# Two middle stages of a token tower, rebuilt in tiles of eight sequences

## The chip, the cores and the metric

One core of a Trainium2 chip runs the whole program, all in float32 but a few bfloat16 products. The metric is device microseconds of one execution, as the median of several. TensorE (PE, with its weight loads PEld), VectorE (DVE), ScalarE (ACT), GpSimd (POOL) and SyncE (SP) each work through a queue of their own in order, and wait for one another by semaphores.

## The reference, cut to what matters

A residual `h` of 128 sequences by 128 tokens by 64 features passes through eight blocks, each of which adds to it a function of its layer norm. Blocks five and six are the ones touched here.

```python
def _L2_attn_ref(x, Wq, bq, Wk, bk, Wv, bv, beta):       # x = layernorm(h)
    Q, K, V = (einsum('bsd,ed->bse', x, W) + b for W, b in ((Wq, bq), (Wk, bk), (Wv, bv)))
    attn = einsum('bse,bte->bst', Q, K) / 8
    absdiff = abs(idx[:, None] - idx[None, :])
    bias = sum(beta[n] * cos(2 * pi * absdiff / T) for n, T in enumerate((24.0, 720.0)))
    return einsum('bst,bte->bse', softmax(attn + bias), V)

def _L2_ffn_ref(x, route_id, Wi, bi, Wr, br, Ws, bs, Wo, bo):
    h = relu(x @ Wi.T + bi)                              # 64 -> 128
    for l in range(2):                                   # each sequence pair has one expert of 16
        h = relu(h @ Ws[l] + bs[l] + h @ Wr[l, route].T + br[l, route] + h)
    return h @ Wo.T + bo                                 # 128 -> 64
```

## The kernel before

`build` (L2828) runs the blocks one after the other; each is a function with one block of code per engine, and a barrier stands between two of them. `h` stays in SBUF with the token on the partition and (sequence, feature) along the free axis, so a tile of `G = 4` sequences is 128x256. Blocks A to D already use tiles of `W = 8` sequences (128x512), laid out by `sweep_wide` (L660): three slots unrolled, a hardware loop over two slots, three unrolled.

**Periodic attention (E, `periodic_attention`, L1488)** has 32 tiles of four sequences. `in_order` (L92) interleaves pieces of tiles at different distances, on each engine in a written order. For a tile, VectorE takes the layer norm's statistics (`norm_stats`, L149) with GpSimd's power for the inverse root (L1584); TensorE transposes pairs of sequences (L1617) and ScalarE copies both halves of the pair to 64 partitions (L1594), with a 65th row of ones that carries the biases. TensorE makes v (L1624), q and k (L1627, L1629, one product of 512 columns each with 64 outputs) and scores (L1636), four sequences one after the other, each from 64 or 65 rows. VectorE adds the table of cosines (`E_bias`, L1557), takes the maximum (L1559), subtracts (L1562); ScalarE takes the exponential (L1605); TensorE transposes it (L1643), VectorE copies (L1567), TensorE multiplies with v and a column of ones (L1651), and VectorE divides by that column's result and adds to `h` (L1572 to L1575). The order on TensorE is that of its last line:

```python
in_order(pe, [(3, values), (1, turn), (2, scores), (1, project), (2, turn_e)], TILES)
```

**Routed layers (F, `routed_mlp`, L1677)** have 32 tiles of four sequences in `pipeline` (L70). At the start VectorE adds the identity to the shared matrix and that sum to all 16 experts of both layers (L1712 to L1716), so that a layer is one product. GpSimd copies the two experts of a tile, 128x258 each, into `chosen` (`choose`, L1750), which waits until ScalarE has done the second layer two tiles back, `wait_reuse(pool, deep_ready[NL - 1], n - 1)`. TensorE makes the entry (L1798), two layers of two 256-column products (L1811) and the exit (L1819); ScalarE applies the relu with the expert's bias (L1777); VectorE adds the exit's result and its bias to `h` (L1732, L1734).

The weights of both stages are held back and loaded during the second block; the program waits for them (`await_loads`) before E.

## Time and profile before

| | us |
|---|---|
| median of 3 runs (lowest, highest) | 5227.87 (5219.52, 5228.60) |
| profiled execution, its own time | 5222.49 |
| its span, first to last instruction | 5220.8 |
| busy: PE / DVE / ACT / POOL | 4350.3 / 3439.4 / 2879.0 / 2475.9 |
| mean granted TensorE clock | 0.899 of 2.4 GHz |

The busy times are means over stages with different limits, so a stage is read for itself: its stretch of the span, one tile of its timeline, and what its engines waited for. A row of grouped instructions gives their line, engine, operation, output and inputs with shapes, the count, the busy time and the mean of one, and the idle time just before them with what ended it. In a timeline a row has its start, its length, and in brackets the idle time before. A float32 product runs as two instructions, so x8 is four products; a transpose is one.

### The profile page before, as it was taken

How to read it: one execution, taken by the hardware profiler on the slowest of the kernel's cores; microseconds unless marked ns; L12 is line 12 of the kernel's file. 1: busy time of each engine (PE TensorE's matmuls, PEld its weight loads, DVE VectorE, ACT ScalarE, POOL GpSimd, SP SyncE). 2: the span in 40 equal slices, each digit the busy share in tenths (PEclk: the TensorE clock that was granted, in tenths of full speed). 3: DMA queues.
4: the chain of work that ended last, by engine and by line, in shares of the span. 5: the costliest groups of instructions: out<-in, count | busy, mean ns of one | idle time of the engine just before them, and what ended most of it. 6: DMA issues, size and time to landing. Idle time of an engine off the chain costs nothing. (4 is left out here: it accounts for less than half of the span.)

```text
span 5220.8 us, 83491 instructions
## 1 busy us (share of the span) xinstructions
PE 4350.3 (83%) x27226; PEld 2114.1 (40%) x27226; DVE 3439.4 (66%) x4741; ACT 2879.0 (55%) x4602; POOL 2475.9 (47%) x2175
## 2 busy tenths in 40 slices
PE   6787888788887988997768888888888888888697
PEld 3466222355554222555543333333333333333232
DVE  3433666577776776555437888888888888887432
ACT  2322545466664444111437777777777777776354
POOL 7411000255554111000217888888888888888200
PEclk9898999899999999555878999999999999999799
DMA  3000100000000000000002333333333333333001
GB/s 75 13 1 4 26 0 0 5 2 2 2 2 1 1 0 0 0 0 0 0 17 98 130 131 132 133 131 130 130 130 130 130 130 130 131 133 134 0 0 32
DMA packets 78248, 292.64 MB, mean 56 GB/s; under 512 B 36529, under 2 KB 40956, under 8 KB 45180
## 3 DMA queue, kind: packets, MB, share of 16 engines
q1 hardware_dynamic: 73980, 286.05, 15.4%
q0 software_dynamic: 4096, 4.20, 0.4%
q8 instruction: 120, 1.97, 0.2%
q14 instruction: 52, 0.43, 0.0%
HBM read 283.92 MB, written 6.29 MB: 56 GB/s over the span
## 5 line engine op out<-in xcount | busy, mean ns | idle before, releaser
L2154 POOL TENSOR_TENSOR G_state<-G_state,G_c_wide 128x512 f32<-128x512 f32 x1024 | 1294.3, 1281 | 367.5 <-DVE G_state L2065 357.9
L2065 DVE TENSOR_TENSOR_SCAN G_state<-G_decay_ps,G_drive 128x512 f32<-128x512 f32 x1024 | 1201.1, 1208 | 141.0 <-ACT G_decay_ps L2243 140.8
L2394 PE MATMUL G_y_ps<-G_state,ident 128*128 128x512 f32 x2048 | 1086.5, 637 | 17.7 <-DVE G_mixed L2048 17.2
L2255 ACT COPY G_drive<-G_drive_ps 128x512 f32<-128x512 f32 x1024 | 597.3, 584 | 188.2 <-PE G_drive_ps L2384 106.0
L2394 PEld LDWEIGHTS G_y_ps<-G_state,ident 128*128 128x128 f32 x2048 | 342.7, 194 | 446.7 <-issue 323.4
L2384 PE MATMUL G_drive_ps<-G_diag,G_duT 32*128 32x256 f32 x4096 | 326.3, 437 | 175.8 <-ACT G_drive L2255 172.9
L2243 ACT ACTIVATE G_decay_ps<-G_dt,G_af 128x508 f32<-128x508 f32 x512 | 351.4, 686 | 87.7 <-DVE G_state L2065 84.9
L2243 ACT ACTIVATE G_decay_ps<-G_dt,G_ab 128x508 f32<-128x508 f32 x512 | 354.4, 692 | 72.0 <-DVE G_state L2065 72.0
L2384 PEld LDWEIGHTS G_drive_ps<-G_diag,G_duT 32*128 32x128 f32 x4096 | 202.8, 202 | 389.9 <-ACT G_drive L2255 372.7
L1216 POOL TENSOR_TENSOR C_e<-C_e 128x512 f32<-128x512 f32 x128 | 162.2, 1267 | 284.4 <-ACT C_e L1276 284.4
L859 DVE TENSOR_TENSOR L0m_hid<-L0m_hid,L0m_cw_ps 128x1024 f32<-128x1024 f32 x128 | 156.2, 1220 | 138.0 <-PE L0m_cw_ps L998 109.2
L1282 ACT COPY C_eT<-C_eT_ps 128x512 f32<-128x512 f32 x256 | 150.8, 589 | 152.6 <-PE C_eT_ps L1355 152.6
L1355 PE MATMUL C_eT_ps<-ident,C_e 128*128 128x128 f32 x1024 | 167.3, 286 | 74.0 <-ACT C_eT L1282 74.0
L939 ACT ACTIVATE L1m_hid<-L1m_hid_ps,L_ffn_b 128x1024 f32<-128x1024 f32 x128 | 142.5, 1114 | 156.1 <-PE L1m_hid_ps L976 156.0
L939 ACT ACTIVATE L0m_hid<-L0m_hid_ps,L_ffn_b 128x1024 f32<-128x1024 f32 x128 | 142.4, 1113 | 147.2 <-PE L0m_hid_ps L976 146.9
L859 DVE TENSOR_TENSOR L1m_hid<-L1m_hid,L1m_cw_ps 128x1024 f32<-128x1024 f32 x128 | 156.2, 1220 | 99.6 <-PE L1m_cw_ps L998 92.4
L2673 DVE TENSOR_TENSOR H_two<-H_two,H_w_pair 128x1024 f32<-128x1024 f32 x64 | 78.5, 1226 | 194.0 <-ACT H_two L2702 194.0
L1584 POOL TENSOR_TENSOR E_rstd<-E_var,neg_half 128x4 f32<-128x4 f32 x32 | 32.2, 1006 | 357.9 <-DVE E_var L157 357.9
L892 POOL TENSOR_TENSOR L0m_rstd<-L0m_var,neg_half 128x8 f32<-128x8 f32 x16 | 26.2, 1636 | 370.4 <-DVE L0m_var L783 370.4
L1146 DVE TENSOR_REDUCE C_top<-C_s_ps 128x8 f32<-128x1024 f32 x128 | 156.3, 1221 | 58.2 <-PE C_s_ps L1344 58.2
L1150 DVE TENSOR_TENSOR C_e<-C_s_ps,C_top 128x1024 f32<-128x1024 f32 x128 | 156.8, 1225 | 21.7 <-DVE C_top L1146 18.1
L1355 PEld LDWEIGHTS C_eT_ps<-ident,C_e 128*128 128x128 f32 x1024 | 107.5, 141 | 146.2 <-ACT C_eT L1282 100.7
(434 smaller groups left out, 8601.2 us busy)
## 6 DMA issues: line engine op xcount, KB each, us to landing
G_c_wide<-G_c_rows SPq DMA_DIRECT2D x256, 1024.0 KB, 4.7
h<-in_positions_dram SPq DMA_DIRECT2D x1, 4096.0 KB, 12.6
out_dram<-h SPq DMA_DIRECT2D x1, 4096.0 KB, 20.7
As_rows<-in_L_tok_W_dram,A_ids POOLq DMA_INDIRECT x128, 2.5
G_c_rows<-G_low SPq DMA_DIRECT2D x64, 32.0 KB, 4.5
L_ffn_w<-in_L_ffn_W_dram SPq DMA_DIRECT2D x6, 256.0 KB
C_alibi<-in_alibi_dram SPq DMA_DIRECT2D x1, 464.0 KB, 3.1
H_w<-in_L_ffn_W_dram SPq DMA_DIRECT2D x2, 128.0 KB
```

The source lines that it names most:

```text
L859: nc.vector.tensor_tensor(hid[:, e % 4, :, :], hid[:, e % 4, :, :], cw_ps[:, :, :], ALU.mult).then_inc(gated, 1)
L939: nc.scalar.activation(hid[:, e % 4, :, :], hid_ps[:, e % 2, :, :], ACT.Gelu, bias=b1[:, e:e + 1]).then_inc(hid_ready, 1)
L1146: nc.vector.tensor_reduce(top[:, r, :, :], s_ps[:, :, r, :, :], X, ALU.max).then_inc(top_ready, 1)
L1150: nc.vector.tensor_tensor(e[:, q % 2, r, :, :, :], s_ps[:, :, r, :, :], bc(top[:, r, :, :], T), ALU.subtract).then_inc(shifted, 1)
L1216: nc.gpsimd.tensor_tensor(e64[:, :, :, :], e[:, q % 2, r, :, :, 0:64], e[:, q % 2, r, :, :, 64:128], ALU.add).then_inc(e64_ready, 1)
L1355: ins = nc.tensor.transpose(eT_ps[:, j, :], e[:, q % 2, r, j, u, :], ident[:, :])
L2065: nc.vector.tensor_tensor_scan(state[:, slot % RING, :], decay_ps[:, slot % 2, :, :].rearrange("p g t -> p (g t)"), drive[:, slot // HALF ...
L2154: nc.gpsimd.tensor_tensor(here, here, c_wide[:, slot // QUAD % 2, slot % QUAD, :], ALU.mult).then_inc(weighted, 1)
L2243: nc.scalar.activation(decay_ps[:, slot % 2, :, 1:], dt[:, k * (1 + p), :].rearrange("p (g t) -> p g t", g=G)[:, :, 1:], ACT.Exp, scale=S[ ...
L2255: nc.scalar.copy(dst, src).then_inc(drive_copied, 1)
L2384: ins = nc.tensor.matmul(drive_ps[:, b, (g % 2) * HALF * BLK:(g % 2 + 1) * HALF * BLK], duT[rows, k, g, :], diag[rows, k, g, side * HALF:( ...
L2394: nc.tensor.matmul(y_ps[:, :], ident[:, :], state[:, slot % RING, :], start=(s == 0), stop=(s == NST - 1)).then_inc(summed, 1)
```

## The change

E: the tile has eight sequences; the transposed pair keeps its 128 partitions, so that the even sequences lie on rows 0 to 63 and the odd ones on 64 to 127, and weights lie twice, on both halves. q, k, v and scores are made by pairs of products, one on each half. The table of cosines becomes a product of rank four, cos(a - b) = cos a cos b + sin a sin b for two periods, which TensorE puts under the scores: VectorE's addition of the bias goes. The biases of q and k go into the emptying copies, that of v is added at the end by GpSimd, which also adds to `h`. ScalarE takes over the square, the emptying of v and the copy of the transposed weights. One PSUM tile (`ring_ps`) holds in turn the transposed x, q and k, and v. F gets the same tiles of eight sequences and four experts, the same division of the norm, and its bias `bo` on GpSimd. The sums of expert and shared matrices are formed on GpSimd, in slot 0 of E (`mix_experts`). Both stages use `sweep_wide`, 16 slots.

E, the table and VectorE:

E, the table and VectorE:

E, the table and VectorE:

```diff
+    token = np.arange(T, dtype=np.float64)
+    waves = np.zeros((2, D, NS, T))
+    for n, period in enumerate(PERIODS):
+        waves[:, 2 * n, n] = np.cos(2.0 * np.pi * token / period)
+        waves[:, 2 * n + 1, n] = np.sin(2.0 * np.pi * token / period)
...
+                def center(n):
...
+                    nc.vector.scalar_tensor_tensor(out=xc[:, :, :], in0=bc(total[:, :], D), scalar=-1.0 / D, in1=x,
+                                                   op0=ALU.mult, op1=ALU.add).then_inc(xc_ready, 1)
...
+                def variance(n):
+                    dve.wait_ge(sq_ready, n + 1)
+                    nc.vector.tensor_reduce(total[:, :], sq[:, :, :], X, ALU.add).then_inc(summed, 1)
+                    dve.wait_ge(summed, n + 1)
+                    nc.vector.tensor_scalar(var[:, :], total[:, :], 1.0 / D, EPS, ALU.mult, ALU.add).then_inc(var_ready, 1)
...
+                def scaled(n):
...
+                    wait_reuse(dve, turned, n)
+                    nc.vector.tensor_tensor(xn[:, :, :], xc[:, :, :], bc(rstd[:, :], D), ALU.mult).then_inc(xn_ready, 1)
+                def empty_k(n, p):
...
+                    nc.vector.tensor_scalar(kT[:, p, :, :], ring_ps[:, 1, :, :], S["E_bk"][:, 0:1], None, ALU.add).then_inc(k_emptied, 1)
...
+                def shift(n, p):
...
+                    nc.vector.tensor_reduce(top[:, :, :], s_ps[:, :, :, :], X, ALU.max).then_inc(top_ready, 1)
...
+                    nc.vector.tensor_tensor(e[:, p, :, :, :], s_ps[:, :, :, :], bc(top[:, :, :], T), ALU.subtract).then_inc(shifted, 1)
...
+                def weigh(r, n, p):
...
+                    if r == 0:
+                        wait_reuse(dve, h_done, n - 1)
...
+                    nc.vector.tensor_tensor(dst, o_ps[:, r, :, 0:D], bc(rsum[:, r, :], D), ALU.mult).then_inc(o_done, 1)
+                def slot(_, n, p):
+                    if isinstance(n, int) and n == -1:
+                        center(0)
+                        variance(0)
+                        scaled(0)
+                    if inside(n):
+                        shift(n, p)
+                    if inside(n + 2):
+                        center(n + 2)
+                    if inside(n - 1):
+                        weigh(0, n - 1, 1 - p)
+                    if inside(n + 1):
+                        empty_k(n + 1, 1 - p)
+                    if inside(n - 1):
+                        weigh(1, n - 1, 1 - p)
+                    if inside(n + 2):
+                        variance(n + 2)
+                        scaled(n + 2)
```

E, GpSimd and ScalarE:

```diff
+                def add(n, p):
+                    pool.wait_ge(o_done, 2 * n + 2)
+                    nc.gpsimd.tensor_tensor(o[:, p, :, :], o[:, p, :, :], mid(S["E_bv"][:, :], W), ALU.add).then_inc(bv_done, 1)
+                    pool.wait_ge(bv_done, n + 1)
+                    hn = h[:, bass.ds(n * W, W), :]
+                    nc.gpsimd.tensor_tensor(hn, hn, o[:, p, :, :], ALU.add).then_inc(h_done, 1)
...
+                def slot(_, n, p):
+                    if isinstance(n, int) and n == -1:
+                        power(0)
+                    if inside(n + 2):
+                        power(n + 2)
+                    if isinstance(n, int) and n == 0:
+                        mix_experts(nc, S, pool, mixed)
+                    if inside(n - 1):
+                        add(n - 1, 1 - p)
...
+                def square(n):
+                    act.wait_ge(xc_ready, n + 1)
+                    wait_reuse(act, summed, n)
+                    nc.scalar.activation(sq[:, :, :], xc[:, :, :], ACT.Square).then_inc(sq_ready, 1)
...
+                def copy_x(n):
+                    act.wait_ge(turned, n + 1)
+                    wait_reuse(act, v_filled, n)
+                    nc.scalar.copy(xT[:, :, :], ring_ps[:, 0, :, :]).then_inc(xT_ready, 1)
...
+                    nc.scalar.activation(qT[:, p, :, :], ring_ps[:, 0, :, :], ACT.Identity, bias=bq[:, 0:1], scale=SCALE).then_inc(q_emptied, 1)
...
+                def empty_v(n, p):
+                    act.wait_ge(v_filled, n + 1)
+                    wait_reuse(act, o_ready, 2 * n - 2)
+                    nc.scalar.copy(v[:, p, :, :, 0:D], ring_ps[:, :, :, 0:D]).then_inc(v_emptied, 1)
...
+                def slot(_, n, p):
+                    if isinstance(n, int) and n == -1:
+                        square(0)
+                    if inside(n - 1):
+                        copy_eT(0, n - 1)
+                    if inside(n + 1):
+                        copy_x(n + 1)
+                    if inside(n - 1):
+                        copy_eT(1, n - 1)
+                    if inside(n + 1):
+                        empty_q(n + 1, 1 - p)
+                    if inside(n):
+                        exponential(n, p)
+                    if inside(n + 1):
+                        empty_v(n + 1, 1 - p)
+                    if inside(n + 2):
+                        square(n + 2)
```

E, TensorE:

```diff
+                    wait_reuse(pe, v_emptied, n)
+                    for q in range(PAIRS):
+                        ins = nc.tensor.transpose(ring_ps[:, 0, q, :], xn[:, 2 * q:2 * q + 2, :].rearrange("p g d -> p (g d)"), ident[:, :])
+                    ins.then_inc(turned, 1)
+                def queries_keys(n):
+                    if isinstance(n, int):
+                        pe.wait_ge(xT_ready, n + 1)
+                    for k in range(2):
+                        for r in range(2):
+                            half = slice(r * D, (r + 1) * D)
+                            ins = nc.tensor.matmul(ring_ps[half, k, :, :], S["E_w" + "qk"[k]][half, :], xT[half, :, :], start=True, stop=True)
+                    ins.then_inc(qk_filled, 1)
+                def values_in(n):
+                    pe.wait_ge(q_emptied, n + 1)
+                    pe.wait_ge(k_emptied, n + 1)
+                    for q in range(PAIRS):
+                        for r in range(2):
+                            half = slice(r * D, (r + 1) * D)
+                            ins = nc.tensor.matmul(ring_ps[:, r, q, 0:D], xT[half, q, :], S["E_wv"][half, :], start=True, stop=True)
+                    ins.then_inc(v_filled, 1)
                 def scores(n, p):
+                    pe.wait_ge(q_emptied, n + 1)
+                    pe.wait_ge(k_emptied, n + 1)
+                    wait_reuse(pe, shifted, n)
+                    for r in range(2):
+                        half = slice(r * D, (r + 1) * D)
+                        nc.tensor.matmul(s_ps[:, r, :, :], weighted[half, 1, :], mid(waves[half, :], PAIRS), start=True, stop=False)
+                    for q in range(PAIRS):
+                        for r in range(2):
+                            half = slice(r * D, (r + 1) * D)
+                            ins = nc.tensor.matmul(s_ps[:, r, q, :], qT[half, p, q, :], kT[half, p, q, :], start=False, stop=(q == PAIRS - 1))
                     ins.then_inc(s_ready, 1)
...
+                def slot(_, n, p):
+                    if inside(n):
+                        scores(n, p)
+                    if inside(n - 1):
+                        turn_e(n - 1, 1 - p)
+                    if inside(n + 1):
+                        turn(n + 1)
+                    if inside(n - 1):
+                        values(0, n - 1, 1 - p)
+                    if inside(n + 1):
+                        queries_keys(n + 1)
+                    if inside(n - 1):
+                        values(1, n - 1, 1 - p)
+                    if inside(n + 1):
+                        values_in(n + 1)
```

F, the sums, and the order on GpSimd, ScalarE and TensorE:

```diff
+def mix_experts(nc, S, pool, mixed):
+    ws, mix = S["F_ws"], S["F_mix"]
+    for l in range(NL):
+        nc.gpsimd.tensor_tensor(ws[:, l, :], ws[:, l, :], S["ident"][:, :], ALU.add).then_inc(mixed, 1)
+    pool.wait_ge(mixed, NL)
+    for l in range(NL):
+        nc.gpsimd.tensor_tensor(mix[:, l, :, 0:HID], mix[:, l, :, 0:HID], mid(ws[:, l, :], NR), ALU.add).then_inc(mixed, 1)
+        nc.gpsimd.tensor_tensor(mix[:, l, :, HID], S["F_br"][:, l, :], S["F_bs"][:, l:l + 1].to_broadcast([HID, NR]), ALU.add).then_inc(mixed, 1)
...
+                def slot(_, n, p):
+                    if isinstance(n, int) and n == -1:
+                        center(0)
+                        variance(0)
+                        scaled(0)
+                    if inside(n + 2):
+                        center(n + 2)
+                    if inside(n - 1):
+                        output(n - 1)
+                    if inside(n + 2):
+                        variance(n + 2)
+                        scaled(n + 2)
...
+                    wait_reuse(pool, second_ready, n - 1)
+                    for q in range(PAIRS):
+                        expert = nc.gpsimd.value_load(S["F_route"][0:1, bass.ds(n * PAIRS + q, 1)], min_val=0, max_val=NR - 1)
+                        ins = nc.gpsimd.tensor_copy(chosen[:, p, q, :, :], mix[:, :, bass.ds(expert, 1), :].rearrange("p l a j -> p l (a j)"))
                     ins.then_inc(chosen_ready, 1)
...
+                def slot(_, n, p):
+                    if isinstance(n, int) and n == -1:
+                        power(0)
+                    if inside(n + 1):
+                        choose(n + 1, 1 - p)
+                    if inside(n + 2):
+                        power(n + 2)
+                    if inside(n - 1):
+                        add_bo(n - 1)
...
+                def slot(_, n, p):
+                    if isinstance(n, int) and n == -1:
+                        square(0)
+                    if inside(n):
+                        first(n, p)
+                    if inside(n + 1):
+                        copy_x(n + 1)
+                    if inside(n + 2):
+                        square(n + 2)
+                    if inside(n + 1):
+                        entry(n + 1)
+                    if inside(n):
+                        second(n, p)
...
+                    for r in range(2):
+                        half = slice(r * D, (r + 1) * D)
+                        ins = nc.tensor.matmul(hid_ps[:, r, :, :], S["F_wi"][half, :], xT[half, :, :], start=True, stop=True)
...
+                def slot(_, n, p):
+                    if inside(n):
+                        first(n, p)
+                    if inside(n + 1):
+                        turn(n + 1)
+                    if inside(n - 1):
+                        last(n - 1)
+                    if inside(n + 1):
+                        entry(n + 1)
+                    if inside(n):
+                        second(n, p)
```

## Rows read from the trace of the kernel before

**Rows 1.** Busy time by stretch: the two stages, then the other attention.

```profile
core 0: us, PE busy (x) PEld busy (x) DVE busy (x) ACT busy (x) POOL busy (x), PEclk, DMA share, GB/s
2070.33:2460.20 389.87, 350.87 (x1088) 224.88 (x1088) 222.57 (x484) 63.77 (x129) 32.20 (x32) 0.50 0.00 0
2460.20:2700.28 240.08, 163.60 (x640) 118.91 (x640) 107.34 (x263) 92.00 (x224) 58.27 (x96) 0.79 0.00 0
988.00:1640.00 652.00, 545.59 (x7496) 343.16 (x7492) 465.72 (x584) 414.19 (x662) 357.31 (x404) 1.00 0.01 2
```

**Rows 2.** Timeline of E, TensorE: one tile from transposes to transposes.

```profile
2232.59 1.12 PE L1643 MATMUL E_eT_ps<-ident,E_e 128*128 128x128 f32 x4
...
2244.40 0.90 PE L1643 MATMUL E_eT_ps<-ident,E_e 128*128 128x128 f32 x3
```

**Rows 3.** Waits in F, 2485 to 2690 us: who waited for whom, total, times, longest.

```profile
PE F_deep_ps L1811 <- POOL F_chosen L1750: 58.0, 30, 3.1
```

**Rows 4.** Groups of instructions, VectorE: busy and mean ns, idle before.

```profile
L1150 DVE TENSOR_TENSOR C_e<-C_s_ps,C_top 128x1024 f32<-128x1024 f32 x128 | 156.8, 1225 | 21.7 <-DVE C_top L1146 18.1 <-PE C_eT_ps L1355 2.5
L1146 DVE TENSOR_REDUCE C_top<-C_s_ps 128x8 f32<-128x1024 f32 x128 | 156.3, 1221 | 58.2 <-PE C_s_ps L1344 58.2
...
L1573 DVE TENSOR_TENSOR E_o<-E_o_ps,E_rsum 128x256 f32<-128x256 f32 x32 | 13.6, 425 | 1.1
...
L772 DVE SCALAR_TENSOR_TENSOR L1m_xc<-L1m_total,h 128x512 f32<-128x512 f32 x16 | 11.1, 692 | 0.6
...
L1572 DVE RECIPROCAL E_rsum<-E_o_ps 128x4 f32<-128x4 f32 x32 | 5.9, 183 | 67.9 <-PE E_o_ps L1651 67.9
L1715 DVE TENSOR_TENSOR F_mix<-F_mix,F_ws 128x2048 f32<-128x2048 f32 x2 | 4.6, 2290 | 0.0
```

**Rows 5.** Groups of instructions, ScalarE.

```profile
L939 ACT ACTIVATE L1m_hid<-L1m_hid_ps,L_ffn_b 128x1024 f32<-128x1024 f32 x128 | 142.5, 1114 | 156.1 <-PE L1m_hid_ps L976 156.0
L1276 ACT ACTIVATE C_e<-C_e 128x1024 f32<-128x1024 f32 x128 | 136.4, 1066 | 30.3 <-DVE C_e L1150 28.7
...
L1265 ACT COPY C_v<-C_ring_ps 128x512 f32<-128x512 f32 x64 | 34.4, 589 | 16.9 <-PE C_ring_ps L1409 16.9
```

**Rows 6.** Groups of instructions, GpSimd.

```profile
L1205 POOL TENSOR_TENSOR C_rstd<-C_var,neg_half 128x8 f32<-128x8 f32 x16 | 26.3, 1646 | 87.1 <-DVE C_var L1135 87.1
L1750 POOL COPY F_chosen<-F_mix 128x258 f32 x64 | 26.2, 410 | 144.9 <-ACT F_deep L1777 134.5 <-issue 10.4
...
L1210 POOL TENSOR_TENSOR h<-h,C_bo 128x512 f32<-128x512 f32 x4 | 5.1, 1268 | 10.0 <-DVE h L1197 8.1 <-DVE h L1185 1.9
```

**Rows 7.** Timeline, stretches at the full clock: bursts of TensorE, one of ScalarE.

```profile
1014.22 1.16 PE L1377 MATMUL C_eT_ps<-ident,C_wide 128*128 128x128 f32 x8 [0.32 <-ACT C_eT L1282]
1015.31 1.14 PE L1409 MATMUL C_ring_ps<-C_wv,C_xT 64*128 64x256 f32 x8
...
1647.23 1.94 PE L1420 MATMUL C_ring_ps<-C_on,C_wo 128*64 128x512 f32 x8
...
2057.52 1.02 PE L976 MATMUL L1m_hid_ps<-L1m_xT,L_ffn_w 64*128 64x512 f32 x4
...
2597.48 1.13 PE L1811 MATMUL F_deep_ps<-F_hid,F_chosen 128*128 128x256 f32 x4 [1.81 <-POOL F_chosen L1750]
...
2599.31 1.00 PE L1819 MATMUL F_y_ps<-F_wo,F_deep 128*128 128x64 f32 x8
2599.57 1.68 ACT L1777 ACTIVATE F_deep<-F_deep_ps,F_chosen 128x256 f32<-128x256 f32 x4 [2.87 <-PE F_deep_ps L1811]
```

**Rows 8.** Timeline of the scan stage: a scaling alone, then beside GpSimd's work.

```profile
2713.71 0.43 DVE L2007 TENSOR_TENSOR G_xn<-G_xc,G_rstd 128x256 f32<-128x256 f32 x1 [1.12 <-POOL G_rstd L2117]
...
2776.86 1.49 DVE L2007 TENSOR_TENSOR G_xn<-G_xc,G_rstd 128x256 f32<-128x256 f32 x1
...
2776.81 2.67 POOL L2154 TENSOR_TENSOR G_state<-G_state,G_c_wide 128x512 f32<-128x512 f32 x2
```

**Rows 9.** Instructions on a weight tile of F: the load's issue, ns and us.

```profile
L2816 SPq DMA_DIRECT2D F_ws<-in_L_ffn_Ws_dram x1: 3587/3587/3587, 546.1 to 546.1; - x1
```

**Rows 10.** Groups of instructions, TensorE: transposes in the other attention.

```profile
L1355 PE MATMUL C_eT_ps<-ident,C_e 128*128 128x128 f32 x1024 | 167.3, 286 | 74.0 <-ACT C_eT L1282 74.0
```

More of the change, by code:

```diff
@@ L1588, in _ @@
+                sweep_wide(pool, slot, 1)
             @block.scalar
             def _(act):
[L1590 to L1596 removed]
@@ L1755, in _ @@
+                sweep_wide(pool, slot, 1)
             @block.scalar
             def _(act):
[L1757 to L1763 removed]
@@ L1782, in _, with square, copy_x @@
-                pipeline(act, [None, turned, first, layer(0), layer(1), None], TILES)
+                def square(n):
+                    act.wait_ge(xc_ready, n + 1)
+                    wait_reuse(act, summed, n)
+                    nc.scalar.activation(sq[:, :, :], xc[:, :, :], ACT.Square).then_inc(sq_ready, 1)
+                def copy_x(n):
+                    act.wait_ge(turned, n + 1)
+                    wait_reuse(act, hid_filled, n)
+                    nc.scalar.copy(xT[:, :, :], xT_ps[:, :, :]).then_inc(xT_ready, 1)
@@ new lines, in second @@
+                def second(n, p):
+                    act.wait_ge(second_filled, n + 1)
+                    wait_reuse(act, y_ready, n)
+                    for q in range(PAIRS):
+                        ins = nc.scalar.activation(deep[:, 1, q, :], deep_ps[:, 1, q, :], ACT.Relu, bias=chosen[:, p, q, 1, HID:HID + 1])
+                    ins.then_inc(second_ready, 1)
+                def slot(_, n, p):
[11 more added lines that the diff above has]
+                        second(n, p)
@@ L1795, in first, with entry @@
-                def first(n, p):
+                    for q in range(PAIRS):
+                        ins = nc.tensor.transpose(xT_ps[:, q, :], xn[:, 2 * q:2 * q + 2, :].rearrange("p g d -> p (g d)"), ident[:, :])
+                    ins.then_inc(turned, 1)
+                def entry(n):
                     pe.wait_ge(xT_ready, n + 1)
                     wait_reuse(pe, hid_ready, n)
-                    nc.tensor.matmul(hid_ps[:, :], S["F_wi"][:, :], xT[:, p, :], start=True, stop=True).then_inc(hid_ps_ready, 1)
@@ L1815, in last @@
-                def last(n, p):
-                    pe.wait_ge(deep_ready[NL - 1], n + 1)
-                    wait_reuse(pe, y_used, 2 * n)
-                    for g in range(G):
-                        ins = nc.tensor.matmul(y_ps[:, g, :], deep[:, NL - 1, g * P:(g + 1) * P], S["F_wo"][:, :], start=True, stop=True)
-                    ins.then_inc(y_ready, 1)
-                pipeline(pe, [None, turn, first, layer(0), layer(1), last], TILES)
+                    for r in range(2):
+                        half = slice(r * D, (r + 1) * D)
+                        ins = nc.tensor.matmul(hid_ps[:, r, :, :], S["F_wi"][half, :], xT[half, :, :], start=True, stop=True)
@@ new lines, in entry, with first @@
+                    ins.then_inc(hid_filled, 1)
+                def first(n, p):
+                    pe.wait_ge(chosen_ready, n + 1)
+                    pe.wait_ge(hid_ready, n + 1)
+                    wait_reuse(pe, first_ready, n)
+                    for q in range(PAIRS):
+                        ins = nc.tensor.matmul(deep_ps[:, 0, q, :].rearrange("p (r t) -> p r t", r=2), chosen[:, p, q, 0, 0:HID], hid[:, :, q, :],
+                                               start=True, stop=True)
+                    ins.then_inc(first_filled, 1)
@@ new lines, in second, with last @@
+                def second(n, p):
+                    pe.wait_ge(first_ready, n + 1)
+                    wait_reuse(pe, second_ready, n)
+                    for q in range(PAIRS):
+                        ins = nc.tensor.matmul(deep_ps[:, 1, q, :], chosen[:, p, q, 1, 0:HID], deep[:, 0, q, :], start=True, stop=True)
+                    ins.then_inc(second_filled, 1)
+                def last(n):
+                    pe.wait_ge(second_ready, n + 1)
+                    wait_reuse(pe, y_used, n)
+                    for q in range(PAIRS):
+                        for r in range(2):
+                            ins = nc.tensor.matmul(y_ps[:, 2 * q + r, :], deep[:, 1, q, r * P:(r + 1) * P], S["F_wo"][:, :], start=True, stop=True)
+                    ins.then_inc(y_ready, 1)
```

329 lines of the change are left out of this document (128 added, 201 removed).

## The prediction

> **What bounds the kernel now.** I read the busy time by stretches first, to cut out the two stages that the change rebuilds; then the timeline of one tile of each, for what ends last there; then the grouped rows of other stages that already work in tiles of 8 sequences, because they hold the new instructions in the new shapes.
>
> The periodic attention ("E") runs from 2070.33 to 2460.20 us and the routed layers ("F") from there to 2700.28: 389.9 and 240.1 us, 630 of the span's 5220.8 [rows 1]. Nothing else is edited, so all that can change lies there. In E the reader is to see TensorE busy for 350.9 of 389.9 us at a granted clock of 0.50, the lower of its two levels (1.2 GHz). One tile of four sequences takes 2244.40 - 2232.59 = 11.81 us from transposes to transposes [rows 2], and 32 of them make 378 us: E is a TensorE queue at half speed. VectorE (222.6 us) has room. F is different: TensorE is busy 163.6 of 240.1 us at 0.79, and waits 58.0 us in 30 tiles for the expert matrices that GpSimd copies [rows 1, 3]. GpSimd itself waited 134.5 us until ScalarE was done with the layer before [rows 6]. F is a ring of waits of 7.1 to 7.5 us per four sequences.
>
> **The change part by part.** Both stages now make 16 slots of eight sequences, and every engine has its order written out. I price a slot by the longest chain that closes on itself.
>
> E, the chain. VectorE's queue runs: maximum and subtraction (1.22 + 1.23, from PSUM), centring of tile n+2 (0.69 + 0.69), the first half's reciprocal and scaling (0.18 + 0.43), the copy of k (priced as 0.69), and, when ScalarE has squared, the variance (0.69 + 0.18) [rows 4]. Then it stands waiting for GpSimd's power, 1.65 us for eight columns [rows 6], and scales (0.69). What is new is that the squaring sits behind ScalarE's emptying of v, that behind TensorE's v products, and these behind VectorE's copy of k. So k copy, v products, two ScalarE passes (0.59 each [rows 5]), variance, power and scaling come one after the other, and the next tile's maximum is queued behind them on VectorE. The v products are 16 instructions of 64 rows; eight such of 256 columns took 1.14 us side by side, eight of 64 columns with all rows 1.00 us, or 2.0 less the overlap for 16 [rows 7]: bounds 0.6 and 1.7, I take 1.1. The scaling also meets GpSimd's addition, which starts as soon as the power is done: in the scan stage the same pair made a scaling of 0.43 us last 1.49, while GpSimd's row covered it [rows 8], so 1.06 more; ends 0 and 1.27. Sum: 2.45 + 1.38 + 0.61 + 0.69 + 1.1 + 1.18 + 0.87 + 1.65 + 1.75 = 11.7, and ten hand-overs at 0.07 (L1150 lost 18.1 us in 128 of them [rows 4], unrolled code less) give 12.4 us.
>
> E, TensorE. Bias pair 1.02 (64x512 in two halves of the rows), products 1.14, transposes 1.16 + 0.6, values 2 x 1.00, q and k 1.94 (as the 128*64 products), v 1.1 [rows 7]: 8.96, or 8.2 us when each burst's last 0.1 lies under the next. That is inside the chain at the full clock. At the half clock it is 16.4 and sets the slot. The bias now costs TensorE a burst and saves VectorE a pass; it is hidden at the full clock only.
>
> E, the clock. The nearest row is F of before: there TensorE stops for about 2 us in every tile [rows 3], and the granted clock was 0.79 [rows 1], so it went up and down. The new slot of E leaves TensorE 4 us of stops, before the transposes of x (the wait for the scaling) and before the v products. I take 0.83, a little more than F had with its start and end in it: a third of the time at 1.2 GHz, 2/3 x 12.4 + 1/3 x 16.4 = 13.7 us a slot.
>
> E, sum. Before the first scores: constants 1, statistics of tile 0 5.6, and transposes, q/k, copies and v 7 (half clock at first): 14. Fifteen slots: 205.5. After the last scores: 13 (scores 2, softmax 3.5, transposes to weighing 4, two GpSimd additions 2.54, hand-overs). The expert sums, on GpSimd in slot 0: two of 128x2048 at 4 x 1.27 = 5.1 [rows 6] and small ones, 11.5 us, in a slot in which GpSimd has 13.7 - 1.65 - 2.54 = 9.5 free; behind them is queued the power of tile 3, for which VectorE waits, and VectorE's two-input operations stand while such a sum runs [rows 8]. I take 4, ends 0 and 10. With 1.3 us between the stages E takes 238, and saves 152.
>
> F. The sums (2 x 2.29 on VectorE [rows 4]) leave the start. Two rings close a slot. ScalarE's: copy 0.59, then TensorE's entry 1.02 and second layer 1.9 (two bursts of 1.13 less overlap), then ScalarE's second and first layers 1.68 each: 6.9, with hand-overs 7.2 [rows 5, 7]. TensorE's: 1.9 + 0.6 + 1.7 + 1.0 + 1.9 less overlap = 6.6, plus a wait for the scaled tile, whose power stands behind GpSimd's four copies of experts (0.41 each [rows 6], and the loading of an index ahead of each). I take 7.5. The ring of before breaks because the copy of tile n+1 starts when n-1 is done and has a whole slot. That leaves TensorE no stop of before's kind; the other attention, in tiles of eight too, ran at 1.00 [rows 1], and I price F so after its start. Lead-in 11 (statistics 5.6; transposes, copy, entry and relu 5), fifteen slots 112.5, the last tile through both layers to the addition of the bias 11, three more at the half clock, 1.4 to the next stage: 139.5, saving 100.6.
>
> At nothing: six more small loads join SP's queue at about 546 us, and E starts at 2070 [rows 9]; the two additions that leave VectorE lie beside its next slot on GpSimd, but for the 1.06 counted.
>
> Sum: 152 + 100.6 = 252.6 off the profiled execution's 5222.5 us is 4969.9. The runs' median is 5.4 above that execution, so I forecast **4975**.
>
> One rule speaks against the change. The new E moves between 128-row, 64-row and 64x64 products five times a slot. The rows show no price: a 64-row burst began at 1015.31 while the 128-row one before it ended at 1015.38 [rows 7]. The Trainium skill, "TensorEngine Tiling (Array Packing)", Key Properties, says that changing the tiling mode drains TensorE. Were a drain the 0.1 us that I took off each burst, an estimate would be 0.5 us a slot, of which the half-clock third shows: 3 us, and 4978 in place of 4975. No row bears it out, and I leave it out.
>
> **The rivals.**
> *E stays at 1.2 GHz throughout.* For it: the 389.9 us of before were all at 0.50, with TensorE busy nearly throughout [rows 1]. Against: the other attention, with its products packed in the same way, ran at 1.00 [rows 1]. Slot 16, E 16 + 240 + 15 + 1.3 = 272, saving 118: **5009**. Page rule beside it: the Trainium skill, "TensorE: Matmul & The Clock Gate", Part 4, says that the full clock does not engage for transposes, and a slot has twelve. The trace disagrees: the attention with 1536 transposes, whose first group alone is 167.3 us busy, ran at 1.00 [rows 1, 10].
> *The halves do not overlap* for these shapes. For it: no 64x64 pair on both diagonals is in the trace; against: rows and columns each do overlap [rows 7]. Then v 1.7, q and k 3.5, products 1.9, entry 1.9: the E slot grows by 1.8, F's by 0.9: 15 x 2.7 = 40, **5015**.
> *F is not at the full clock.* At the half clock its slot is 2 x 6.6 = 13.2; fifteen of them are 85 more: **5060**; a third of that if it alternates as before.
> *E is at the full clock.* Slot 12.4: 12.5 + 186 + 12 + 4 + 1.3 = 216: **4953**, and 4942 if hand-overs cost nothing.
> *Slower: the slots don't overlap.* The buffers of x, the scores and the turned weights are single; if one guard holds a tile's whole chain inside its slot, E's slot is 5.6 + 3.8 + 2.1 + 3.5 + 1.2 + 0.6 + 2.0 + 0.6 + 2.5 + 1.5 = 23.4 and F's 21 at the full clock: 16 x 44.4 = 710 against 630, **5308**. It decides from 39 us for the two slots together ((630 - 4) / 16). For it: the wait of VectorE for the power. Against: q, k, v, weights and sums are doubled, and each guard looks one or two tiles back.
>
> **How the numbers follow.** Forecast 0.56 (4958 to 4998 by itself); E at half clock 0.15; no overlap 0.09; F's clock 0.05; E at full clock 0.13; slots that don't overlap 0.02. The range of 4935 to 5025 leaves out F's clock, the last case and tails of the others, 0.17 in all. A change of 0.2% (10 us) is about what measurement can tell here. All cases but the last are faster by far: faster 0.97, same 0.01, slower 0.02.
>
> **What would show it.** In the profile after: E about 238 us long with 16 tiles 13 to 14 apart, and the clock between 0.7 and 0.9; VectorE's idle time before its scaling ended by GpSimd's power, and that scaling near 1.7 us; GpSimd's large additions near 5 us each and one long slot 1 or 2; F near 139 us with 7 to 8 us a tile at 1.00, and no more waits of TensorE for the copied experts. Wrong would be: v products over 1.7 us (no overlap), an E clock of 0.50, F below 0.95, or a stage other than these two whose length moves by over 5 us.

## The result

The rebuilt kernel takes 4971.72 us (median of 4 runs, 4967.98 to 4980.0) against 5225.98 for the kernel before beside it: a ratio of 0.9517, 95% interval 0.9501 to 0.9534, or 254 us less. The forecast was 4975. The profiled execution took 4980.0 us, with a span of 4978.2.

**The profile after, by stretches.** Columns as in [rows 1]: the two rebuilt stages, then the scan stage behind them (from its first instruction to its last product), whose code is the same; and that stage in the kernel before.

```profile
core 0: us, PE busy (x) PEld busy (x) DVE busy (x) ACT busy (x) POOL busy (x), PEclk, DMA share, GB/s
2076.08:2298.33 222.25, 167.09 (x1152) 111.65 (x1152) 128.68 (x198) 71.98 (x113) 79.54 (x54) 0.82 0.00 0
2298.33:2437.01 138.68, 117.57 (x640) 90.53 (x640) 69.80 (x96) 84.24 (x176) 74.46 (x96) 0.93 0.00 0
2437.01:4581.92 2144.91, 1872.93 (x8192) 813.67 (x8192) 1727.66 (x1688) 1565.84 (x2722) 1715.42 (x1376) 0.93 0.35 127
```

```profile
2700.28:4824.20 2123.92, 1847.86 (x8192) 810.04 (x8192) 1727.02 (x1688) 1567.35 (x2722) 1715.60 (x1376) 0.93 0.35 128
```

Against [rows 1] the periodic attention (E) fell from 389.9 to 222.3 us and the routed layers (F) from 240.1 to 138.7: 269.0 us less. The reader is to see what the other rows took back. The scan stage of before lasted 2123.9 us and is now 2144.9, 21.0 more with the same instructions, and the stages ahead of E took 2076.08 in place of 2070.33. 269.0 less 26.7 gives the 242.5 by which the two profiled executions differ, to within 0.2; by the medians 15 us of the 269 are lost outside the two stages.

**One slot of E at the full clock** (timeline: start, length, and in brackets the idle time before and what ended it):

```profile
2187.16 1.21 DVE L1569 TENSOR_REDUCE E_top<-E_s_ps 128x8 f32<-128x1024 f32 x1
...
2191.52 0.74 DVE L1565 TENSOR_SCALAR E_kT<-E_ring_ps,E_bk 128x512 f32<-128x512 f32 x1
...
2192.41 1.11 PE L1709 MATMUL E_ring_ps<-E_wv,E_xT 64*128 64x64 f32 x16 [0.45 <-DVE E_kT L1565]
...
2193.63 0.58 ACT L1651 COPY E_v<-E_ring_ps 128x512 f32<-128x512 f32 x1 [1.03 <-PE E_ring_ps L1709]
2194.11 0.63 ACT L1636 ACTIVATE E_sq<-E_xc 128x512 f32<-128x512 f32 x1
...
2194.78 0.69 DVE L1553 TENSOR_REDUCE E_total<-E_sq 128x8 f32<-128x512 f32 x1 [1.97 <-ACT E_sq L1636]
...
2195.75 1.65 POOL L1608 TENSOR_TENSOR E_rstd<-E_var,neg_half 128x8 f32<-128x8 f32 x1 [7.39 <-DVE E_var L1555]
...
2197.36 1.26 POOL L1612 TENSOR_TENSOR E_o<-E_o,E_bv 128x512 f32<-128x512 f32 x1
2197.43 1.74 DVE L1560 TENSOR_TENSOR E_xn<-E_xc,E_rstd 128x512 f32<-128x512 f32 x1 [1.76 <-POOL E_rstd L1608]
...
2199.10 1.21 DVE L1569 TENSOR_REDUCE E_top<-E_s_ps 128x8 f32<-128x1024 f32 x1
2199.23 0.66 PE L1691 MATMUL E_ring_ps<-ident,E_xn 128*128 128x128 f32 x4 [2.88 <-DVE E_xn L1560]
```

From maximum to maximum 11.94 us. Read down, each row of the chain starts within 0.3 us of the end of the one above it: copy of k, v products, emptying, squaring, variance, power, scaling. TensorE stands 2.88 us before the transposes of x, for the scaling, and the scaling lasts 1.74 us with GpSimd's addition beside it (2197.36 to 2198.62). Three of the fifteen slots are at 1.00 throughout and take 11.94 to 12.02 us; the others, but for the last, take 12.8 to 15.3.

**One slot of F** (same view):

```profile
2372.63 0.66 PE L1949 MATMUL F_xT_ps<-ident,F_xn 128*128 128x128 f32 x4 [0.51 <-DVE F_xn L1844]
...
2373.12 1.90 PE L1981 MATMUL F_y_ps<-F_wo,F_deep 128*128 128x64 f32 x16
...
2375.20 0.69 DVE L1849 TENSOR_TENSOR h<-h,F_y_ps 128x512 f32 x1 [1.30 <-PE F_y_ps L1981]
2375.80 0.68 DVE L1837 TENSOR_REDUCE F_total<-F_sq 128x8 f32<-128x512 f32 x1
...
2376.77 1.65 POOL L1870 TENSOR_TENSOR F_rstd<-F_var,neg_half 128x8 f32<-128x8 f32 x1 [1.30 <-DVE F_var L1839]
...
2378.45 1.75 DVE L1844 TENSOR_TENSOR F_xn<-F_xc,F_rstd 128x512 f32<-128x512 f32 x1 [1.76 <-POOL F_rstd L1870]
...
2380.26 0.66 PE L1949 MATMUL F_xT_ps<-ident,F_xn 128*128 128x128 f32 x4 [0.53 <-DVE F_xn L1844]
```

A ring of 7.63 us, at a granted clock of 1.00: transposes, exit, addition to h, variance, power, scaling. The waits of TensorE for copied experts [rows 3] are gone.

### The profile page after: what moved, and what is told of

Its sections match the earlier page's. It is cut to its first block and busy times, and to the rows that moved or that the text cites. A ratio compares the mean times of both kernels' runs of the same rounds, so it can differ in the third digit from the quotient of the medians.

```text
span 4978.2 us, 82280 instructions
## 1 busy us (share of the span) xinstructions
PE 4152.3 (83%) x27290; PEld 1981.6 (40%) x27290; DVE 3307.1 (66%) x4287; ACT 2877.8 (58%) x4538; POOL 2539.2 (51%) x2197
## 5 line engine op out<-in xcount | busy, mean ns | idle before, releaser
L2568 PE MATMUL G_y_ps<-G_state,ident 128*128 128x512 f32 x2048 | 1106.8, 648 | 17.7 <-DVE G_mixed L2222 17.2
L892 POOL TENSOR_TENSOR L0m_rstd<-L0m_var,neg_half 128x8 f32<-128x8 f32 x16 | 26.2, 1636 | 370.3 <-DVE L0m_var L783 370.3
L892 POOL TENSOR_TENSOR L1m_rstd<-L1m_var,neg_half 128x8 f32<-128x8 f32 x16 | 26.2, 1636 | 251.4 <-DVE L1m_var L781 251.4
```

The source lines that it names most:

```text
L2568: nc.tensor.matmul(y_ps[:, :], ident[:, :], state[:, slot % RING, :], start=(s == 0), stop=(s == NST - 1)).then_inc(summed, 1)
```

## The experiments

The time of each kernel stands against the kernel before, run beside it; the stage lengths are those of its own profile.

| run | median us | ratio, 95% interval | E us, clock | F us | scan us |
|---|---|---|---|---|---|
| new_again | 4968.2 | 0.9512 (0.9496 to 0.9528) | 224.0, 0.81 | 138.2 | 2139.0 |
| e_add_first | 4973.7 | 0.9518 (0.9502 to 0.9533) | 227.3, 0.76 | 138.2 | 2139.3 |
| e_filler | 4965.3 | 0.9505 (0.9489 to 0.9521) | 219.6, 0.87 | 139.8 | 2138.3 |
| e_diag | 4965.6 | 0.9502 (0.9486 to 0.9518) | 220.7, 0.83 | 138.2 | 2139.1 |
| e_square_first | 4928.8 | 0.9419 (0.9404 to 0.9434) | 177.1, 0.94 | 138.5 | 2141.1 |
| e_square_gate | 4909.9 | 0.9402 (0.9387 to 0.9418) | 161.9, 0.96 | 139.9 | 2132.1 |
| f_bo_late | 5018.4 | 0.9610 (0.9594 to 0.9626) | 225.5, 0.80 | 180.0 | 2133.1 |
| f_var_first | 4964.0 | 0.9499 (0.9483 to 0.9515) | 225.5, 0.80 | 132.8 | 2139.7 |
| mix_dve | 4979.3 | 0.9532 (0.9516 to 0.9548) | 225.9, 0.79 | 143.4 | 2143.0 |
| best | 4900.9 | 0.9369 (0.9357 to 0.9382) | 161.8, 0.96 | 133.9 | 2133.6 |

Four of the profiles have E as the change left it (the first one, new_again, f_bo_late, f_var_first): 222.3 to 225.5 us at 0.80 to 0.82. A difference of up to 3 us in E shows nothing. The whole times of e_add_first, e_filler, e_diag, f_var_first and mix_dve lie within 0.3% of the changed kernel's 4968 to 4972, so these are judged by their stages.

### The changed kernel again, and the scan stage

> The changed kernel once more, unedited. In its first profile the two rebuilt stages took 222.3 us (periodic attention) and 138.7 us (routed layers), 269.0 less than before, but the execution as a whole only 242.5 less: the stages ahead of them took 5.7 us more and the scan stage behind them 2144.9 in place of 2123.9, though their code is the same. Theory: the length of the scan stage depends on where in its loop the granted clock falls, which differs from execution to execution; then the two rebuilt stages repeat within 3 us and the scan stage comes out anywhere from 2124 to 2146. Rival: the changed program makes the scan stage slower for good (its place in memory, its code loading); then it is 2145 within 2 us again.

E and F repeat; the scan stage is 2139.0, between the two, as the theory has it. With the old attention and routed layers in place, an idle moment was then put ahead of the scan stage (16 fills, and 32 in old_pause2):

```diff
                 pipeline(dve, [norm, None, None, None, None, output], TILES)
+                for k in range(16):
+                    nc.vector.memset(sq[:, k % G, k // G * 4:k // G * 4 + 4], 0.0)
```

> The kernel before, with VectorE idling for about 1 us (16 tiny fills of a buffer that nobody reads) between the routed layers and the scan stage. In the profile of before the scan stage took 2123.9 us; in nine profiles of the new attention and routed layers and their variants, with the same code in it, 2132 to 2145. Theory: its length hangs on where the falls of the granted clock (31 or 32 in each of these traces) meet its loop, and so on the moment at which it starts; then at least one of the two pauses makes it 2130 or longer. Rival: the old program always has 2124; then both stay within 2122 to 2127.

> As the pause of 1 us, with 32 fills: about 2 us. Theory: the scan stage is 2130 or longer in at least one of the two. Rival: 2122 to 2127 in both.

The fills took only 0.28 and 0.67 us. The scan stage by stretches, first with the short pause, then with the long one:

```profile
2715.84:4838.84 2123.00, 1845.07 (x8192) 808.02 (x8192) 1726.63 (x1688) 1567.30 (x2722) 1715.20 (x1376) 0.94 0.35 128
```

```profile
2707.95:4858.43 2150.48, 1878.00 (x8192) 815.45 (x8192) 1695.05 (x1688) 1568.18 (x2722) 1717.14 (x1376) 0.93 0.34 126
```

The same program around the same stage gives 2123.0 and 2150.5, and the single executions took 5236.99 and 5256.69 us. So the stage gets this long without the new code too. The traces show where the time goes: the scaling of three tiles in a row, before and after.

```profile
3036.29 1.49 DVE L2007 TENSOR_TENSOR G_xn<-G_xc,G_rstd 128x256 f32<-128x256 f32 x1
...
3101.12 1.49 DVE L2007 TENSOR_TENSOR G_xn<-G_xc,G_rstd 128x256 f32<-128x256 f32 x1
...
3166.01 1.48 DVE L2007 TENSOR_TENSOR G_xn<-G_xc,G_rstd 128x256 f32<-128x256 f32 x1
```

```profile
2909.69 1.49 DVE L2181 TENSOR_TENSOR G_xn<-G_xc,G_rstd 128x256 f32<-128x256 f32 x1
...
2974.04 1.49 DVE L2181 TENSOR_TENSOR G_xn<-G_xc,G_rstd 128x256 f32<-128x256 f32 x1
...
3040.16 1.49 DVE L2181 TENSOR_TENSOR G_xn<-G_xc,G_rstd 128x256 f32<-128x256 f32 x1
```

From the fifth tile on, in all fourteen traces, the granted clock falls once in each tile. In the two executions with a short stage (before and old_pause1) it falls at the same place, 14.3 to 14.5 us after the scaling, and every tile takes 64.8 to 64.9 us; in the other twelve the place wanders from 13.9 to 17.3 us, and the tiles take 64.2 to 67.3, on average 65.2 to 65.8. So the length of the stage goes with the place of the falls; which of the two sets the other was not tried apart, and why none of the eleven profiles with the new stages (2132 to 2145) and two of three with the old ones (2123 to 2124) have steady falls stays open.

### The attention: GpSimd's additions ahead of the power

```diff
+                    if inside(n - 1):
+                        add(n - 1, 1 - p)
                     if inside(n + 2):
                         power(n + 2)
...
-                    if inside(n - 1):
-                        add(n - 1, 1 - p)
```

> One edit in the periodic attention, on GpSimd: the two additions to the last tile (bias of v, then h) stand ahead of the power instead of behind it. Theory of the prediction: the scaling lasts 1.74 us instead of 0.69 only because GpSimd's addition runs beside it, and it lies on the chain that closes a slot; then the scaling falls to 0.7, a slot at the full clock from 11.94 to 10.9 us, and the stage from 222.3 to 207 (203 to 211). Rival: TensorE at the half clock sets most slots, so the scaling gets shorter but the stage loses under 5 us (217 to 222). Second rival: the additions now hold the power up behind them; then the wait for the power grows by what the scaling loses, and the stage stays at 222 or grows.

Its timeline, the scaling and what follows it on TensorE:

```profile
2198.29 0.69 DVE L1560 TENSOR_TENSOR E_xn<-E_xc,E_rstd 128x512 f32<-128x512 f32 x1 [1.76 <-POOL E_rstd L1608]
2198.90 1.22 DVE L1569 TENSOR_REDUCE E_top<-E_s_ps 128x8 f32<-128x1024 f32 x1
2199.03 1.11 PE L1691 MATMUL E_ring_ps<-ident,E_xn 128*128 128x128 f32 x4 [2.16 <-DVE E_xn L1560]
...
2201.68 1.97 PE L1700 MATMUL E_ring_ps<-E_xT,E_wq 64*64 64x512 f32 x4
```

The scaling is 0.69, as the theory has it, and the one slot at the full clock took 10.97. But the stage took 227.3, 2 to 5 us more than in the four profiles with E unedited: nine slots in a row took 13.63 to 13.66, each with a mean clock of 0.75. TensorE still stops for 2.16 us, the clock falls in every slot, and the products behind the stop run at the half clock (1.11 and 1.97 above, 0.66 and 1.07 at the full one). The first rival's mechanism held, though outside its 217 to 222: what the chain gave, the clock took.

### The attention: products in the stop, and other products for q and k

```diff
+                def warm(n):
+                    wait_reuse(pe, o_done, 2 * n - 2)
+                    for q in range(PAIRS):
+                        for r in range(2):
+                            nc.tensor.matmul(o_ps[:, r, q, D + 2:P], ident[:, :], ident[:, 0:P - D - 2], start=True, stop=True)
...
                         turn_e(n - 1, 1 - p)
+                    if inside(n + 1):
+                        warm(n)
```

> One edit in the periodic attention, on TensorE: eight float32 products of 128 rows by 62 columns are put into its stop ahead of the transposes of x (2.89 us, waiting for the scaling), into columns that nobody reads; 0.9 us at the full clock, 1.8 at the half, both inside the stop. Theory: the clock stands at 0.82 in this stage because TensorE stops; with the stop shortened it is above 0.93, most slots take 12.0 us, and the stage goes from 222.3 to 210 (207 to 214). Rival: the clock falls because of the kinds of products (64 rows, 64 by 64, transposes), whatever the stops; it stays at 0.80 to 0.85 and the stage at 220 to 226.

The stop fell to 1.16 us (the fill takes 1.90 at the full clock, twice the price), and the clock rose to 0.87 only; the stage is 2.7 us below the lowest of the four with E unedited, no more than those differ. Neither end of the expectation.

```diff
                     for k in range(2):
-                        for r in range(2):
-                            half = slice(r * D, (r + 1) * D)
-                            ins = nc.tensor.matmul(ring_ps[half, k, :, :], S["E_w" + "qk"[k]][half, :], xT[half, :, :], start=True, stop=True)
+                        ins = nc.tensor.matmul(ring_ps[:, k, :, :], S["E_w" + "qk"[k]][:, :], xT[:, :, :], start=True, stop=True)
```

> One edit in the periodic attention: q and k are each one product of 512 columns with 128 rows and 128 outputs, against weights that stand twice on the diagonal of a 128x128 tile with zeros beside them, in place of two 64x64 products side by side. By the rows of the changed kernel, two pairs took 1.98 us at the full clock; two products should take about 1.8. Theory A: it is the 64x64 pairs that let the granted clock fall in this stage (0.82); then the clock is above 0.90, and the stage goes from 222 to 205 to 214. Theory B: TensorE's stops decide (2.9 us ahead of the transposes of x), whatever the products; then the clock stays within 0.79 to 0.85 and the stage within 218 to 226.

0.83 and 220.7 us, with the stop still 2.88: theory B. The 64x64 pairs are not what lets the clock fall. The other products kept their kinds here; the next two runs have all products of the changed kernel, at a higher clock.

### The attention: the square earlier, and the additions behind the scaling

```diff
+                    if inside(n + 2):
+                        square(n + 2)
                     if inside(n):
                         exponential(n, p)
                     if inside(n + 1):
                         empty_v(n + 1, 1 - p)
-                    if inside(n + 2):
-                        square(n + 2)
...
                     if inside(n - 1):
+                        if inside(n + 2):
+                            pool.wait_ge(xn_ready, n + 3)
                         add(n - 1, 1 - p)
```

> Two edits in the periodic attention: ScalarE squares tile n+2 ahead of the exponential and the emptying of v (it was behind both), and GpSimd's two additions wait until the scaling is done (they started beside it). The prediction's chain through copy of k, v products, emptying, squaring, variance, power and scaling is broken by it: what is left of the closing chain is shift 2.45, centring 1.38, first weighing 0.6, copy of k 0.75, second weighing 0.6, variance 0.87, power 1.76, scaling 0.7: 9.1 us against 11.94 now. Theory: a slot at the full clock is 9.0 to 9.5, and with a clock of 0.75 to 0.85 a slot is 10.2 to 11.3, so the stage goes from 222 to 178 to 200. Rival: TensorE at the half clock (16.4 a slot) takes all of it back, as with the additions ahead of the power, where slots locked at 13.65 with 0.75: the stage stays at 215 to 227. Second rival: TensorE, now busy nearly throughout, falls to 0.50 as in the kernel before: slot 16, the stage 270.

The stage by stretches, and its timeline around the scaling:

```profile
2067.30:2229.20 161.90, 138.56 (x1152) 99.12 (x1152) 113.79 (x198) 71.97 (x113) 77.21 (x54) 0.96 0.00 0
```

```profile
2179.23 0.62 ACT L1638 ACTIVATE E_sq<-E_xc 128x512 f32<-128x512 f32 x1
...
2180.09 1.11 PE L1711 MATMUL E_ring_ps<-E_wv,E_xT 64*128 64x64 f32 x16 [0.45 <-DVE E_kT L1565]
...
2183.04 0.69 DVE L1560 TENSOR_TENSOR E_xn<-E_xc,E_rstd 128x512 f32<-128x512 f32 x1 [1.76 <-POOL E_rstd L1608]
2183.65 1.22 DVE L1569 TENSOR_REDUCE E_top<-E_s_ps 128x8 f32<-128x1024 f32 x1
2183.86 0.60 PE L1693 MATMUL E_ring_ps<-ident,E_xn 128*128 128x128 f32 x4
2183.91 1.27 POOL L1612 TENSOR_TENSOR E_o<-E_o,E_bv 128x512 f32<-128x512 f32 x1 [0.91 <-DVE E_xn L1560]
```

All three theories were too slow: slots of 8.8 to 9.1 us at 1.00 from the third on, and 161.9 us. The squaring is done before TensorE begins the v products, the scaling comes before TensorE needs it, and the only stop left is 0.45 us. The square alone:

> One of the two edits in the periodic attention alone: ScalarE squares tile n+2 ahead of the exponential and the emptying of v; GpSimd's additions run beside the scaling again (1.74 in place of 0.7). The chain is then 9.1 + 1.05 = 10.1 us, and TensorE, with 8.2 us of work, still stops for about 1.9 us a slot. Theory that the stops decide over the clock: it goes to 0.80 to 0.88, a slot is 11 to 12, the stage 185 to 200. Rival: the square alone was the cause; then the clock is above 0.93, a slot 10.1 and the stage 172 to 184, all of what the two together gave but the 1.05 a slot.

177.1 us, slots of 9.88 to 9.97 at 1.00 from the third on, with stops of 0.83 and 0.45 us: the rival held. The squaring on the chain was the larger cause; the blocked scaling is worth 1.05 a slot here, where the clock no longer falls, and gave nothing in e_add_first, where it did.

### The routed layers: two orders

```diff
-                    if inside(n + 1):
-                        choose(n + 1, 1 - p)
                     if inside(n + 2):
                         power(n + 2)
+                    if inside(n + 1):
+                        choose(n + 1, 1 - p)
```

> One edit in the routed layers, on GpSimd: power first, then the copies of four experts, then the addition of the exit's bias (it was copies, power, addition). Theory: a slot is 7.61 us because one ring closes it: transposes 0.5, exit 1.9, addition to h 0.69, variance 0.9, power 1.65, scaling 1.75; the scaling is 1.06 too long because the addition runs beside it. Then the scaling falls to 0.7 to 0.9, the slot to what TensorE needs, 7.1, and the stage from 138.7 to 131 (129 to 133). Rival, the rings as the prediction had them (ScalarE's through both layers, 7.2, and TensorE's 7.5): the slot is 7.4 to 7.6 and the stage loses under 4 us. Second rival: the copies come too late, and TensorE waits for them: slot over 7.6.

```profile
2424.46 1.89 POOL L1876 COPY F_chosen<-F_mix 128x258 f32 x4
2424.54 0.86 DVE L1844 TENSOR_TENSOR F_xn<-F_xc,F_rstd 128x512 f32<-128x512 f32 x1 [1.76 <-POOL F_rstd L1870]
...
2426.41 1.99 PE L1965 MATMUL F_deep_ps<-F_hid,F_chosen 128*128 128x256 f32 x8 [2.27 <-POOL F_chosen L1876]
```

The second rival: the scaling fell to 0.86, but the copies now stand behind a power that hangs on this slot's exit, TensorE waits 2.27 us for them, and a slot takes 9.44, or 11.14 where the clock falls too. The wait of [rows 3] came back by another door.

```diff
+                    if inside(n + 2):
+                        variance(n + 2)
                     if inside(n - 1):
                         output(n - 1)
                     if inside(n + 2):
-                        variance(n + 2)
                         scaled(n + 2)
```

> One edit in the routed layers, on VectorE: the variance of tile n+2 stands ahead of the addition of tile n-1's exit to h instead of behind it. Theory: the slot of 7.61 us is closed by the ring transposes, exit, addition to h, variance, power, scaling; with the variance ahead of the addition, the exit is off that ring, TensorE's 7.1 us set the slot, TensorE waits no more for the scaled tile, and the stage goes from 138.5 to 131 (129 to 133). Rival: another ring closes at nearly the same length (ScalarE's, priced at 7.2 in the prediction, or the copies of experts that wait for ScalarE's second layer): slot 7.4 to 7.6, the stage 135 to 139.

```profile
2363.33 1.75 DVE L1844 TENSOR_TENSOR F_xn<-F_xc,F_rstd 128x512 f32<-128x512 f32 x1 [1.03 <-POOL F_rstd L1871]
...
2370.24 1.75 DVE L1844 TENSOR_TENSOR F_xn<-F_xc,F_rstd 128x512 f32<-128x512 f32 x1 [1.10 <-POOL F_rstd L1871]
```

Slots of 6.91 to 7.29 us from the third on, the stage 132.8, as the theory has it: the ring was what closed the slot. The scaling still takes 1.75.

### The sums on VectorE, and the best of these

> The expert sums go back to VectorE, at the start of the routed layers, as in the kernel before. Prediction: the sums cost 4 us (0 to 10) in the slot of the periodic attention where GpSimd makes them, and 2 x 2.29 us and small ones at the start of the routed layers. So the periodic attention should lose 0 to 4 us (222 to 218), by the trace rather 0, since the power behind the sums waited for VectorE and not for GpSimd, and the routed layers gain 5.5 to 6.5 us (138.5 to 144.5). Rival: the sums on GpSimd slow the whole first part of the attention; then that stage loses 5 us or more and the two placements tie.

F is 143.4, 5.2 longer, a little under the expected 5.5 to 6.5. E as a whole took 225.9, no less than with the sums in it; what they cost there shows in VectorE's centring, beside a sum in the changed kernel and then without sums:

```profile
2110.49 2.09 DVE L1548 SCALAR_TENSOR_TENSOR E_xc<-E_total,h 128x512 f32<-128x512 f32 x1
```

```profile
2102.97 0.69 DVE L1548 SCALAR_TENSOR_TENSOR E_xc<-E_total,h 128x512 f32<-128x512 f32 x1
```

The scaling ahead of it took 0.93 beside the small sums and 0.69 without, so the chain is 1.6 us longer with them. The first two slots took 13.23 and 13.52 us against 12.99 and 11.84; the first at 0.50 in both, the second at 0.86 against 0.97. GpSimd's queue itself was not late:

```profile
2112.61 4.16 POOL L1794 TENSOR_TENSOR F_mix<-F_mix,F_ws 128x2048 f32<-128x2048 f32 x1
2116.72 0.22 POOL L1795 TENSOR_TENSOR F_mix<-F_br,F_bs 128x16 f32<-128x16 f32 x1
2117.56 1.65 POOL L1608 TENSOR_TENSOR E_rstd<-E_var,neg_half 128x8 f32<-128x8 f32 x1 [0.62 <-DVE E_var L1555]
```

The power behind the sums waited 0.62 us for VectorE, not VectorE for it.

> Three edits together: in the periodic attention the square ahead of the exponential and GpSimd's additions behind the scaling, in the routed layers the variance ahead of the addition to h. They lie in different stages, so they should add: 4910 (the two in the attention) less 5.7 (138.5 to 132.8 in the routed layers) is 4904 (4895 to 4914). Rival: the routed layers start at another moment of the clock and lose what they gained at their slow start; then 4910.

4900.9 us (4898.25 to 4905.41), inside the expected 4895 to 4914, with E at 161.8 and F at 133.9: the edits add, and the kernel takes 0.9369 of the time before.

## Why the prediction was right

**The chain of E: right.** Priced at 11.7 and 0.7 of hand-overs, measured 11.94 in all at the full clock: the hand-overs were priced too high. Copy of k 0.74 (0.69), v products 1.11 (1.1), scaling 1.74 (1.75). By the Trainium skill, "SBUF — State Buffer", section "Who interferes with whom", a VectorE instruction with two inputs in SBUF contends with a GpSimd instruction that reads SBUF. The trace agrees: 1.74 beside the addition, 0.69 without it, and in e_add_first a reduction beside the additions (2195.32) kept its 0.69. The variance behind it, with one input of eight columns, took 0.49 there in place of 0.17 and ended with the addition, which that rule does not cover.

**TensorE's products: right.** q and k took 1.86 us from their start to that of the next burst (1.94), bias and v 1.11 each: the halves overlap on both diagonals. Of the drain's 0.5 us a slot little can be there: in a slot of 8.82 (e_square_gate, from 2183.65) TensorE stood 0.43 and worked 8.39 where bursts of 8.2 were added up, and by the shapes in the timeline a slot changes its kind of product four times, not five.

**The clock of E: right.** 0.83 taken by likeness to F of before, 0.82 measured; its rivals 0.50 and 1.00 both failed. The runs point to the stops as the cause, and not to the products (0.83 with q and k as full products, 1.00 in e_square_gate's slots with every product as it was): stops of 2.89, 2.16 and 1.16 us went with 0.82, 0.76 and 0.87; stops of 0.83 and less with 1.00 from the fourth slot on. The 0.76 is out of order, so the length of the stop alone does not set the clock; what the work between two stops adds was not tried apart. The Trainium skill, "TensorE: Matmul & The Clock Gate", Part 4, would have no full clock for transposes; slots with twelve of them ran at 1.00. They are 1.7 of TensorE's 8.4 us there, so what a stretch of transposes alone would get no run here shows. Why the attention of before stood at 0.50 throughout was not tried.

**E's sum: 15.7 us too long.** To the first scores 13.5 (14), fifteen slots of 13.04 from scores to scores, with the sums in them (13.7 and 4 for the sums), the rest 12.3 (13) and 0.9 (1.3). Mis-sized are the slots with the sums, 195.6 for 209.5: the sums by 2.4, since they cost 1.6 on VectorE's chain, and the slot by the rest. The large additions took 4.16 each and not 5, and no slot 1 or 2 stood out: 13.5 and 12.0 us.

**F's sum: right in size, its ring wrong.** 138.7 for 139.5, a slot of 7.61 for 7.5. (The parts as written add up to 138.9, which would make the forecast 4974.) The stage's mean clock was 0.93, under the 0.95 named as a sign against me, but from the third slot on it was 1.00, and the half clock of the start was priced apart. Yet I closed the slot with ScalarE's ring and TensorE's queue; it was the ring over the exit and the addition to h, with the same blocked scaling that I had counted in E and forgotten in F.

**What failed: that nothing else moves.** I had named a stage that moves by over 5 us as a sign against me, and the scan stage moved by 21 in the profile. The two stages gave 16 us more than I said, and the untouched ones took 27 back in this execution and about 15 by the medians: that the forecast came within 3 us of the median is luck, because two errors met.

## What to carry to other kernels

Where TensorE stops once in every slot, a shorter chain may give nothing, because the clock falls behind the stop and takes the gain back; take most of the stop away, and chain and clock improve together (222 to 162 us here, with 0.45 us of stops left). Look in the other engines' written orders for the step that needs nothing new, here a square and a variance, and put it ahead of those that wait. Before you move work behind another on GpSimd, name who waits for it in the next slot: the same kind of move cost 41 us in the routed layers.

## What the runs showed of the hardware

A stage with the same code took 2123.0 to 2150.5 us, 1.3%, from one execution to another, and its tiles 64.8 to 64.9 us each where the clock fell at one place of every tile, 64.2 to 67.3 where it did not. Judge an edit by its own stage first, and by the whole only beyond that.
